# Own batch's keys only in the attention scores, block 0's normalization rows spread by TensorE, and the turned query parts summed on GpSimd

### What is the reference?

```python
def _L0_attn_ref(x, gamma, Wq, Wkv, Wo):        # x: 32 batches, 64 tokens, 512
    h, dh = (16, 128)
    mu = jnp.mean(x, axis=-1, keepdims=True)
    var = jnp.var(x, axis=-1, keepdims=True)
    xn = (x - mu) * jax.lax.rsqrt(var + EPS) * gamma
    q = (xn @ Wq).reshape(b, n, h, dh).transpose(0, 2, 1, 3)
    kv = xn @ Wkv
    k, v = (kv[..., :dh], kv[..., dh:])
    q = q * cos + _rotate_half(q) * sin
    k = k * cos + _rotate_half(k) * sin
    q = q * scale
    sim = jnp.einsum('bhid,bjd->bhij', q, k)
    sim = jnp.where(causal, neg, sim)
    attn = jax.nn.softmax(sim, axis=-1)
    out = jnp.einsum('bhij,bjd->bhid', attn, v)
    return out.transpose(0, 2, 1, 3).reshape(b, n, h * dh) @ Wo
...
x = x + _L0_attn_ref(_L0_cond_ref(cond_2048, x, ...), ...)
```

### Which lines change?

Four things change. The scores of a batch take only its own 64 keys as the moving side, each batch writes one PSUM bank, and the second pair's scores no longer wait for the masks of the first. The sum of the two parts of a turned query head is made by GpSimd instead of VectorE. Block 0's rows of means and reciprocal roots are spread over the partitions by TensorE products with a broadcast identity column, into two PSUM banks that VectorE reads; the other blocks' rows still come from DRAM, the means' load now being issued earlier. In the GRU stage ScalarE issues the store of a turned `w_down` tile after the statistics of the step instead of ahead of them.

```diff
--- before.py
+++ after.py
@@ -30,6 +30,7 @@
 NTILE = T // TILE_T
 Q_BANKS = 4
 PV_BANKS = (5, 2, 3)
+MEAN_BANK, RSTD_BANK = 4, 6
 LN_EPS = 1e-5
 DT, EPS, ALPHA, BETA, CLAMP = 0.01, 0.08, 0.7, 0.8, 20.0
 FP8_MAX = 448.0
@@ -271,9 +272,9 @@
             sem(n) for n in ("gx_mm", "gates_mm", "rz_done", "rh_done", "npre_done", "n_done",
                              "zh_done", "omz_done", "nz_done", "h_done", "hT_done", "hs_cp"))
         gate_bits, bias_kept, gate_seed = sem("gate_bits"), sem("bias_kept"), sem("gate_seed")
-        (part_done, tok_mean_mm, tok_var_mm, tok_mean_done, dev_done, tok_rstd_done, tok_v, mean_wr, rstd_wr, mean_ld, rstd_ld, xc_done) = (
+        (part_done, tok_mean_mm, tok_var_mm, tok_mean_done, dev_done, tok_rstd_done, tok_v, mean_wr, rstd_wr, mean_bc_mm, rstd_bc_mm, xc_done) = (
             sem(n) for n in ("part_done", "tok_mean_mm", "tok_var_mm", "tok_mean_done", "dev_done", "tok_rstd_done", "tok_v",
-                             "mean_wr", "rstd_wr", "mean_ld", "rstd_ld", "xc_done"))
+                             "mean_wr", "rstd_wr", "mean_bc_mm", "rstd_bc_mm", "xc_done"))
         var_done, root_done, rows_ld, wo_ld, x1_last = (
             sem(n) for n in ("var_done", "root_done", "rows_ld", "wo_ld", "x1_last"))
         (xn_done, k_mm, v_mm, q_mm, k_parts, kr_done, v_cp, q_ev, qr_done, s_mm,
@@ -352,13 +353,11 @@
             sp.wait_ge(tok_mean_done, 1)
             sp.dma_start(tok_scr[0], tok_mean[0:B, :]).then_inc(mean_wr, 16)
             sp.wait_ge(mean_wr, 16)
-            token_rows(tok_scr[0], mean_bc, 0, BLK, mean_ld)
             sp.wait_ge(hs_cp, PRIMED + T)
+            token_rows(tok_scr[0], mean_bc, BLK, TOK, rows_ld)
             sp.wait_ge(tok_rstd_done, 1)
             sp.dma_start(tok_scr[1], tok_rstd[0:B, :]).then_inc(rstd_wr, 16)
             sp.wait_ge(rstd_wr, 16)
-            token_rows(tok_scr[1], rstd, 0, BLK, rstd_ld)
-            token_rows(tok_scr[0], mean_bc, BLK, TOK, rows_ld)
             token_rows(tok_scr[1], rstd, BLK, TOK, rows_ld)
 
             sp.wait_ge(wgu_wr, PRIMED + 16 * 2 * IC)
@@ -502,6 +501,15 @@
                 keep_state(i, 0)
                 keep_state(i, 1)
 
+            def q_sums(blk):
+
+                for h in range(HEADS):
+                    pool.wait_ge(q_ev, 3 * (HEADS * blk + h + 1))
+                    one = q_rot[:, :, h * T:(h + 1) * T]
+                    pool.tensor_tensor(one, one, turned[h % 2].rearrange("p (b t) -> p b t", t=T), ALU.add).then_inc(qr_done, 1)
+            with pool.Fori(0, NBLK) as blk:
+                q_sums(blk)
+
             def p_step(t, s, st):
 
                 tt = pool.tensor_tensor
@@ -631,8 +639,18 @@
             pe.wait_ge(c_ld, 16 * N_CONST)
             pe.wait_ge(part_done, 2 * T)
             pe.matmul(ps[:, 2, 0:T], quarters, part_mean, start=True, stop=True).then_inc(tok_mean_mm, 1)
+
+            def rows_to_all(bank, row):
+
+                for b in range(BLK_B):
+                    mm = pe.matmul(ps[:, bank, b * T:(b + 1) * T], identf[:, b:b + 1].to_broadcast([P, P]), row, start=True, stop=True)
+                return mm
             pe.wait_ge(dev_done, 1)
             pe.matmul(ps[:, 3, 0:T], quarters, tok_var, start=True, stop=True).then_inc(tok_var_mm, 1)
+            pe.wait_ge(tok_mean_done, 1)
+            rows_to_all(MEAN_BANK, tok_mean).then_inc(mean_bc_mm, 1)
+            pe.wait_ge(tok_rstd_done, 1)
+            rows_to_all(RSTD_BANK, tok_rstd).then_inc(rstd_bc_mm, 1)
 
 
             def out_proj(blk, part):
@@ -680,14 +698,10 @@
 
                 def scores(pr):
                     for b2 in range(2):
-                        if pr:
-
-                            pe.wait_ge(masked, 2 * PAIRS * blk + 2 * pr - 1 + b2)
                         b = 2 * pr + b2
                         for hp in range(HP):
-
-                            o = ps[:, 2 + 2 * b2 + hp // 4, (hp % 4) * P:(hp % 4 + 1) * P]
-                            mm = pe.matmul(o, q_rot[:, b, hp * P:(hp + 1) * P], kr[:, pr * P:(pr + 1) * P], start=True, stop=True)
+                            mm = pe.matmul(ps[:, 2 + b, hp * T:(hp + 1) * T], q_rot[:, b, hp * P:(hp + 1) * P], kr[:, b * T:(b + 1) * T],
+                                           start=True, stop=True)
                         mm.then_inc(s_mm, 1)
 
                 def turned_probs(pr):
@@ -881,6 +895,8 @@
                 act.wait_ge(wd_wr, PRIMED + 16 * k)
                 act.activation(wst[:, 8:IC, :], chunks_of(3, IC - 8), ACT.Copy)
                 act.activation(wst[:, 0:8, :], chunks_of(2, 8), ACT.Copy).then_inc(w_cp, 1)
+
+            def down_store(k):
                 act.wait_ge(w_cp, PRIMED + 2 * IC + k + 1)
                 act.dma_start(wd_scr[:, :, bass.ds(k * P, P)], wst).then_inc(wd_wr, 16)
             rows_of_bias = ((bias_bc, gate_bias), (bias_hn, state_bias))
@@ -889,7 +905,7 @@
             for bank in range(2):
                 act.wait_ge(gate_bits, bank + 1)
                 act.activation(ps[:, bank, :], bias_bc, ACT.Copy).then_inc(gate_seed, 1)
-            def gru_pair(i, scale=None, put_out=None, seeds=True):
+            def gru_pair(i, scale=None, put_out=None, store=None, seeds=True):
 
 
                 gru_step(2 * i, 0, seeds)
@@ -900,6 +916,8 @@
                 if put_out is not None:
                     put_out()
                 parts(2 * i + 1, 1)
+                if store is not None:
+                    store()
 
             def down_rows(q, more):
                 scaled_rows(q + 2 * IC, wdraw, INNER)
@@ -916,11 +934,11 @@
             gru_pair(PREP_D, lambda: down_rows(0, True), lambda: gate_up_out(IC - 1, 1))
             gru_pair(PREP_D + 1)
             with act.Fori(1, NC - 1) as q:
-                gru_pair(2 * q + PREP_D, lambda: down_rows(q, True), lambda: down_out(q - 1))
+                gru_pair(2 * q + PREP_D, lambda: down_rows(q, True), lambda: down_out(q - 1), lambda: down_store(q - 1))
                 gru_pair(2 * q + PREP_D + 1)
-            gru_pair(2 * NC - 2 + PREP_D, lambda: down_rows(NC - 1, False), lambda: down_out(NC - 2))
+            gru_pair(2 * NC - 2 + PREP_D, lambda: down_rows(NC - 1, False), lambda: down_out(NC - 2), lambda: down_store(NC - 2))
             gru_pair(2 * NC - 1 + PREP_D)
-            gru_pair(T // 2 - 1, None, lambda: down_out(NC - 1), seeds=False)
+            gru_pair(T // 2 - 1, None, lambda: down_out(NC - 1), lambda: down_store(NC - 1), seeds=False)
 
             act.wait_ge(part_done, 2 * T)
             act.activation(part_all[:, 0:1], part_sq[:, 0:1], ACT.Sqrt)
@@ -1161,13 +1179,17 @@
             def norm(blk):
 
                 now = bass.ds(blk * BLK, BLK)
+                mean, scale = mean_bc[:, now], rstd[:, now]
+                if isinstance(blk, int) and blk == 0:
+                    mean, scale = ps[:, MEAN_BANK, 0:BLK], ps[:, RSTD_BANK, 0:BLK]
+                    dve.wait_ge(mean_bc_mm, 1)
                 for c in range(NC):
-                    dve.tensor_tensor(xnb[:, c, :], hsT[:, c, now], mean_bc[:, now], ALU.add).then_inc(xc_done, 1)
+                    dve.tensor_tensor(xnb[:, c, :], hsT[:, c, now], mean, ALU.add).then_inc(xc_done, 1)
                 for c in range(NC):
                     dve.wait_ge(xc_done, NC * blk + c + 1)
                     if isinstance(blk, int) and blk == 0 and c == 0:
-                        dve.wait_ge(rstd_ld, 16)
-                    mm = dve.scalar_tensor_tensor(out=xnb[:, c, :], in0=xnb[:, c, :], scalar=gam[:, c:c + 1], in1=rstd[:, now],
+                        dve.wait_ge(rstd_bc_mm, 1)
+                    mm = dve.scalar_tensor_tensor(out=xnb[:, c, :], in0=xnb[:, c, :], scalar=gam[:, c:c + 1], in1=scale,
                                                   op0=ALU.mult, op1=ALU.mult)
                 mm.then_inc(xn_done, 1)
 
@@ -1184,17 +1206,12 @@
 
             def q_out(blk):
 
-                for h in range(HEADS + 1):
-                    if h < HEADS:
-                        dve.wait_ge(q_mm, HEADS * blk + h + 1)
-                        if h >= 2:
-
-                            dve.wait_ge(qr_done, HEADS * blk + h - 1)
-                        rotated(q_rot[:, :, h * T:(h + 1) * T], by_time(turned[h % 2]), by_time(ps[:, h % Q_BANKS, 0:BLK]), 0, q_ev)
-                    if h >= 1:
-                        dve.wait_ge(q_ev, 3 * (HEADS * blk + h))
-                        one = q_rot[:, :, (h - 1) * T:h * T]
-                        dve.tensor_tensor(one, one, by_time(turned[(h - 1) % 2]), ALU.add).then_inc(qr_done, 1)
+                for h in range(HEADS):
+                    dve.wait_ge(q_mm, HEADS * blk + h + 1)
+                    if h >= 2:
+
+                        dve.wait_ge(qr_done, HEADS * blk + h - 1)
+                    rotated(q_rot[:, :, h * T:(h + 1) * T], by_time(turned[h % 2]), by_time(ps[:, h % Q_BANKS, 0:BLK]), 0, q_ev)
 
             def softmax(blk, pr):
 
@@ -1209,7 +1226,7 @@
                 two = (2 * pr, 2 * pr + 1)
```

(3 more changed lines are left out.)

### Where does the old version spend its time?

The page is one execution under the profiler, slowest core; times in us unless marked ns, Lnnn a source line. Parts: engine busy times, 40 slices in busy tenths (PEclk is TensorE's granted clock), DMA queues, the critical chain, the costliest instruction groups (busy, mean ns, idle before and its releaser), DMA issues.

```text
span 1628.8 us, 46380 instructions
## 1 busy us (share of the span) xinstructions
PE 1505.1 (92%) x16624; PEld 933.8 (57%) x16624; DVE 1122.3 (69%) x3565; ACT 591.0 (36%) x1903; POOL 383.0 (24%) x545
## 2 busy tenths in 40 slices
PE   5999999996799999999999998789999999999995
PEld 1333333334675758576766753566666666666662
DVE  1676667765755747575756541578889898898886
ACT  1444445451111020202011110455655555555552
POOL 0221221120000000000000000235556655555650
PEclk9999999998889999999999999999999999999996
DMA  7111211216100000000000004201111111111111
GB/s 306 45 45 50 51 47 56 61 47 168 10 1 8 19 13 13 26 0 26 0 26 1 25 6 167 73 24 30 37 32 35 34 48 40 32 35 35 32 44 39
DMA packets 91035, 72.79 MB, mean 45 GB/s; under 512 B 32480, under 2 KB 82912, under 8 KB 89824
## 3 DMA queue, kind: packets, MB, share of 16 engines
q1 hardware_dynamic: 71184, 59.35, 12.4%
q10 hardware_dynamic: 18032, 6.88, 1.7%
q0 software_dynamic: 1760, 5.77, 1.3%
HBM read 55.03 MB, written 16.94 MB: 44 GB/s over the span
## 4 chain that ended last, share of the span: by engine, by line
PE 68%; DVE 14%; issue 7%; POOL 5%; ACT 4%; DMA 1%; POOLq 0%; DVEq 0%; SPq 0%; ACTq 0%
PE ps L656 14%; PE ps L646 14%; PE ps L584 11%; PE ps L596 10%; PE ps L751 7%; PE ps L690 3%; PE ps L714 3%; DVE mem L1327 2%; POOL mem L532 2%; DVE mem L1278 2%; ACT mem L969 2%; POOL mem L514 2%; PE ps L741 1%; DVE ps L1303 1%; PE ps L667 1%
## 5 line engine op out<-in xcount | busy, mean ns | idle before, releaser
L751 PE MATMUL ps<-mem 128*32 128x128 f32 x8192 | 278.8, 277 | 38.9 <-ACT mem L969 32.9
L751 PEld LDWEIGHTS ps<-mem 128*32 128x32 f32 x8192 | 211.6, 110 | 109.5 <-ACT mem L969 68.9
L646 PE MATMUL ps<-mem 128*128 128x512 f32 x512 | 224.6, 592 | 0.0
L656 PE MATMUL ps<-mem 128*128 128x256 f32 x1024 | 222.3, 379 | 0.0
L510 POOL TENSOR_TENSOR mem<-mem 128x128 f32<-128x128 f32 x64 | 39.6, 618 | 743.3 <-ACT mem L964 743.3
L656 PEld LDWEIGHTS ps<-mem 128*128 128x128 f32 x1024 | 193.9, 190 | 26.0
L584 PE MATMUL ps<-mem 128*32 128x384 f32 x2048 | 181.3, 496 | 9.7 <-DMA mem<-in_W_ih 5.8
L596 PE MATMUL ps<-mem 128*32 128x384 f32 x2048 | 177.6, 487 | 2.4 <-DVE mem L1106 2.4
L936 ACT ACTIVATE mem<-mem 128x512 f32<-128x512 f32 x32 | 19.7, 630 | 392.4 <-DVE mem L1219 392.4
L646 PEld LDWEIGHTS ps<-mem 128*128 128x128 f32 x512 | 95.6, 190 | 109.7 <-issue 109.3
L969 ACT ACTIVATE mem<-mem 128x64 f32<-128x64 f32 x512 | 109.9, 250 | 118.8 <-DVE mem L1278 112.2
(11 more groups left out here) (139 smaller groups left out, 2115.9 us busy)
## 6 DMA issues: line engine op xcount, KB each, us to landing
mem<-x_scr SPq DMA_DIRECT2D x128, 64.0 KB, 1.9
mem<-in_xT SPq DMA_DIRECT2D x64, 64.0 KB, 2.2
mem<-in_Wq SPq DMA_DIRECT2D x1, 4096.0 KB, 12.2
mem<-in_Wo SPq DMA_DIRECT2D x1, 4096.0 KB, 20.1
mem<-in_x SPq DMA_DIRECT2D x16, 256.0 KB, 2.8
x_scr<-mem SPq DMA_DIRECT2D x32, 128.0 KB, 2.3
q_scr<-mem SPq DMA_DIRECT2D x64, 64.0 KB, 1.6
mem<-q_scr SPq DMA_DIRECT2D x64, 64.0 KB, 1.9
```

Source lines behind the costliest of these rows:

```text
L646: mm = pe.matmul(ps[:, 6 + pr, :], aoT[:, h, pr * P:pr * P + P], wo[:, h, :], start=(h == 0), stop=(h == HEADS - 1))
L656: mm = pe.matmul(ps[:, h % Q_BANKS, 0:BLK], wq[:, c, h * DH:(h + 1) * DH], xnb[:, c, :], start=(c == 0), stop=(c == NC - 1))
L751: mm = pe.matmul(ps[32 * j:32 * j + 32, st % 2, 0:P], thT[:, c, :], ct[:, c, j * P:(j + 1) * P], start=False, stop=(c == NC - 1), skip_gro ...
```

### How fast was the old version?

| what | value |
|---|---|
| time, median of 3 | 1623.13 us |
| profiled execution | 1630.71 us, span 1628.8 us |
| busy, share of the span: PE, PEld, DVE, ACT, POOL | 92%, 57%, 69%, 36%, 24% |
| mean granted TensorE clock | 0.975 of full speed |
| TensorE idle from 500 to 1000 us | 4.1 us of 500 |
| granted clock 427 to 432 us; 500 to 1000 us | 0.50; 1.00 |
| L1197 DVE sum of a turned head, 128x256 f32, x128 | 426 ns each |
| L1180 and L1182 DVE, the three multiplications of a head | 425, 422, 422 ns |
| L514 POOL tensor_tensor, 128x128 f32, x192 | 505 ns each |

### What was expected?

The prediction took attention to be bound by TensorE, which never waits from the second block on. Its terms, 0.6 + 3.5 + 2.4 + 3 + 1.5, summed to 11 us, giving 1612 us, range 1595 to 1618.

### Did it help?

The edit hardly moved the run time (-0.21%).

The changed kernel takes 1621.28 us (median of 20 runs, 1617.15 to 1624.52) against 1623.85 us before (20 runs, 1621.97 to 1631.03). The ratio is 0.9979, with a 95% interval of 0.9972 to 0.9986: faster by 3.4 us, between 2.3 and 4.5 (the medians are 2.6 apart). The prediction said 1612, in a range of 1595 to 1618; about 11 us were expected and 3.4 came.

What follows compares the result with a forecast made beforehand.

Steps and rivals of the forecast that it cites:

- the clock term: Block 0's first scores, 6.73 us against 3.57 later: with half the idle time the clock probably holds, gaining 3 us.
- Entry to block 0: Ahead of block 0: 0.6 us from the last store leaving ScalarE's path, 3.5 from the multiplications starting earlier.
- The store's part: Entry into block 0: the last store's 0.56 us leaves ScalarE's path, a gain of 0.6 us.
- The copies of the reciprocal roots: Entry into block 0: TensorE's copies take about 1 us, hidden under four subtractions of 0.42 us each.
- The wait after the query heads: End of block 0's query heads: TensorE's 4.94 us wait falls to about 2.5 us, a gain of 2.4.
- The rival of the prediction: All eight blocks: GpSimd's sums slow VectorE's rotations, 2.1 us each or 17 in all, giving 1628 us; chance of slower 0.03.
- Scores in the later blocks: Seven later blocks: moving columns halve but weight loads bind, gaining 0 to 2 us instead of 25; 1.5 in the sum.

### Why was the prediction wrong?

The prediction gave 11 us, to 1612: 0.6 from a store taken out of ScalarE's path, 3.5 from block 0's rows no longer going through DRAM, 2.4 from a shorter wait of TensorE after block 0's query heads, 3 from a clock that would hold there, and 1.5 from cheaper score products in the later blocks. What was measured is 3.4 us (ratio 0.9979, 0.9972 to 0.9986).

**The main cause is TensorE's granted clock, in good part around block 0.** With products that nobody reads put into TensorE's waits around block 0, the clock stays at 1.00 (2.4 GHz) there, and the changed kernel takes 1612.14 us against 1621.06 for the kernel before with the same treatment: 8.9 us apart. Without them it is 3.4. By the ratios these products save the kernel before 4.1 us and the changed kernel 9.6. So the time removed is about as large as forecast (8 us without the clock term), and some 5.5 us of it are lost again while the granted clock is free to fall; with all intervals taken together that is 1 to 10 us. The timed runs agree: their mean granted clock is 0.976 in the changed kernel against 0.978 before, and 0.986 in both with the added products.

Where the 5.5 us lie is shown in part, by single traces. The stretch from the last GRU product to block 0's query heads was shortened by 5.0 us with the added products and by 2.7 to 2.9 without, and block 0 by 3.1 with them and by 1.2 to 2.9 without (ordinary execution of before). That makes 2.3 to 4.2 us. The rest, as far as the traces can show it, lies behind the attention, where single executions of one kernel differ by 3.4 us.

**The step that failed is the clock term: a held clock was to give 3 us of gain, and the clock takes about 5.5 instead.** Two errors made it.

- It took one trace as the kernel. In that execution (1630.7 us, the median is 1624) the first 32 score instructions of block 0 took 6.73 us, mostly at 1.2 GHz, and block 0 took 70.1 us from its first query product to that of block 1. In a second trace, at 1625.3 us, these 32 took 5.24 us, the mean clock of the stretch from 422 to 462 us was 0.87 instead of 0.64, and block 0 took 62.6 us. Most of the gain that a held clock could bring to block 0 was there already in an ordinary run. Only 1.5 of the 7.5 us between the two lay in the 32 instructions that the term priced. The time of the traced execution, 7 us over the runs' median, stood beside the profile and was not used. That the first traces of the two kernels are 12.9 us apart, near the forecast, is the luck of which executions were traced.
- It took it that a shorter wait means a held clock. TensorE's wait after the query heads did fall, from 4.94 to 2.27 us. In the first trace of the changed kernel the clock fell all the same, 3 us into the scores and with TensorE at work; the 64 score instructions took 11.50 us, and 7.33 in the other trace, where the clock fell behind them. From 422 to 462 us the mean is 0.79 in both, below the 0.87 of an ordinary run before.

**The narrow scores feed this after a long wait; in the changed kernel it isn't shown.** Put into the kernel before by themselves, they made it slower by 5.8 us (ratio 1.0036, 1.0023 to 1.0048). After the same wait of 5 us, 64 narrow instructions took 13.82 us there and 13.88 in the changed kernel with the sum back on VectorE, 216 ns each, and did not get back to 2.4 GHz, where 64 wide ones took 8.80 and 10.29 us in the two traces of before, with the clock back within them. With the wide scores put back into the changed kernel the median did not move (1622.29 us, ratio 0.9981). Four of its twelve runs took 1613 to 1618 us, but in the one of them that was traced 3.4 of 4.5 us were gained in the GRU stage, ahead of any score. The parts do not add up: the sum put back on VectorE costs 4.7 us, the rows put back into DRAM 3.1 and the wide scores nothing, 7.8 in all for a change that gives 3.4; each of these differences is uncertain by 2 to 3 us.

**Entry to block 0: right in kind, 0.6 to 0.9 us too large.** Forecast: 0.6 us from the moved store and 3.5 from the rows spread by TensorE, 4.1 in all. The store's part came: TensorE's wait ahead of the product of the means fell from 4.43 to 3.76 us. The keys' first product starts 12.2 us after the last GRU product instead of 15.4 to 15.7, so 3.2 to 3.5 us sooner. The copies of the reciprocal roots, forecast at about 1 us, took 1.98 at 1.2 GHz, so the multiplications waited for them. The keys and values then cost 5.7 to 5.8 us instead of 5.0 to 5.3, since they now run at 1.2 GHz for longer; 2.7 to 2.9 us are left when the query heads start. With the clock held the entry saves 5.0.

**The wait after the query heads: right.** It was to shrink by 2.4 us, and shrank by 2.67. In the later blocks the engine of the sum makes no difference, as forecast: 542.8 us from block 1 to the last output projection with the sum on either. GpSimd's sum takes 727 ns (900 estimated). The rival of the prediction was that GpSimd's sums slow VectorE's multiplications beside them (its 1628 us should be 1629 by its own terms, 1612 + 17). It is refuted: the multiplications take 425 and 421 ns, against 425 and 422 before.

**Scores in the later blocks: right that half the moving side gives almost nothing, and the gain is even smaller.** Forecast were 0 to 2 us with 1.5 in the sum, since each product still loads 128 weight columns. A stretch of 32 instructions of a later block takes 3.52 us where it took 3.57. From block 1's first query product to the last output projection it is 542.8 us in both traces of the changed kernel, and 543.1 before: 0.3 us. It is the narrow scores' own: 542.8 with them alone in the kernel before, 543.1 with the wide ones back in the changed kernel. Halving the moving side moved the spacing from 112 to 110 ns, so the streamed columns don't set it. The Trainium skill, in "TensorE: Matmul & The Clock Gate", section "LDWEIGHTS (loading the stationary operand)", puts a weight load at its columns divided by 1.2 in ns, 107 for 128 columns; by that rule this spacing is the load's. The traces agree as to the spacing, 110 ns for f32; the time they record for one such load is longer, 203 ns.

**What stays open.** Why a given execution loses the clock early or late in block 0 wasn't found. The Trainium skill, in "TensorE: Matmul & The Clock Gate", section "What's actually happening", says that the number of slow products as a kernel starts varies from run to run of one kernel. The traces agree, with a granted clock of 0.83 to 1.00 over the first 41 us, and show such a variation inside a kernel too, 70.1 and 62.6 us for block 0. The stage after the attention, which the change does not touch, took 619.8 to 624.5 us in these traces with no order by kernel that they can show. The moved store wasn't tried by itself. In the traces of the changed kernel the last GRU product ends 0.3 to 1.6 us later than in those of before. The difference is there by the sixth of the 64 steps, at some 55 us; from there to its end the stage takes 319.3 to 319.4 us in every trace. The clock of the first 41 us goes with it: 0.83 in both traces of the changed kernel, 0.96 and 0.92 in those of before, and 1.00 in the traced execution with the wide scores put back, which ended this stage 3.4 us sooner. That the change is behind it isn't shown, and the narrow scores alone in the kernel before had 0.83 there as well.

### What carries over to other kernels?

Compare the traced execution's time with the runs' median before a stretch at the low clock is priced: here the trace was 7 us slow, and the one block that the forecast counted on took 7.5 us longer in it than in an ordinary execution. When work is taken out of a wait, ask what runs at the low clock next to it; keeping TensorE busy through the waits of the changed kernel, with products that nobody reads, was worth 9 us, more than twice the change itself. A product of 128 moving columns on 128 weight columns got hardly cheaper with 64 (3.52 us for 32 instructions instead of 3.57), and at a low clock the narrow ones were slower in getting the clock back. When an execution is unusually short, look in every stage for where: here 3.4 of 4.5 us lay in a stage that the edit doesn't touch.

### What did the runs show of the hardware?

- The clock can fall while TensorE is at work: after a wait of 2.27 us, 64 score instructions of 64 columns started at 2.4 GHz and took 11.50 us, as the clock fell some 3 us into them.
- It can stay low through work without a pause: after a wait of 5 us, 64 such instructions ran 13.82 us at 1.2 GHz, 216 ns each, against 110 at 2.4 GHz. Wide ones with 128 columns were back at 2.4 GHz within their 8.80 and 10.29 us.
- One kernel took 62.6 or 70.1 us for the same block, with the clock of the stretch at 0.87 and 0.64; the mean durations of VectorE's and ScalarE's instructions there agree within 2 ns.
- The start differs by execution: the granted clock of the first 41 us was 0.83, 0.92, 0.96 or 1.00, and the 64 GRU steps ended between 375.1 and 371.2 us.
- GpSimd's f32 sum of 128x256 elements takes 727 ns and doesn't slow VectorE's multiplications from PSUM beside it, 421 and 425 ns.
